# Second layer's values moved into the attention loop, two merges and a half behind the FFN, scale moved from rows to weights

**Trace summary.** How to read it: one execution, slowest core, us unless ns; L and a number is a source line. 1 busy time by engine, 2 the same in 40 slices (tenths; PEclk the granted TensorE clock), 3 DMA queues, 4 the chain that set the end, 5 groups by cost and what they waited for, 6 DMA issues and landing times.

```text
span 164.1 us, 2088 instructions; the slowest of 8 cores (161.9 to 164.1 us)
## 1 busy us (share of the span) xinstructions
PE 150.3 (92%) x741; PEld 99.6 (61%) x741; DVE 91.5 (56%) x162; ACT 86.4 (53%) x133; POOL 28.0 (17%) x45
## 2 busy tenths in 40 slices
PE   5779999699999999999999979899999888998891
PEld 5644547486686575756656544488897435675470
DVE  0243656968974381827475030533756668984653
ACT  3120168454691775939293644378982426687210
POOL 2020010103404011040404910700000151100010
PEclk9978999999999999999999999999999999999999
DMA  4989999999999999979999999995641000000002
GB/s 99 274 295 314 353 347 315 337 331 333 373 333 329 341 339 333 285 242 323 291 327 317 337 313 322 353 337 221 115 174 56 6 0 0 4 0 4 0 0 72
DMA packets 7867, 37.54 MB, mean 229 GB/s; under 512 B 1517, under 2 KB 1582, under 8 KB 4398
## 3 DMA queue, kind: packets, MB, share of 16 engines
q1 hardware_dynamic: 5982, 25.94, 48.6%
q0 software_dynamic: 1728, 11.01, 21.4%
q10 hardware_dynamic: 144, 0.43, 0.8%
HBM read 37.11 MB, written 0.26 MB: 228 GB/s over the span
## 4 chain that ended last, share of the span: by engine, by line
PE 78%; DVE 9%; DMA 6%; ACT 3%; issue 2%; POOL 0%; SPq 0%; DVEq 0%
PE bank L847 23%; PE bank L900 17%; DMA ring<-in_first 6%; PE bank L870 4%; PE bank L986 4%; PE pair L986 4%; PE pair L883 4%; PE bank L969 3%; PE bank L862 2%; PE bank L891 2%; PE bank L1080 2%; PE bank L1056 1%; PE bank L1090 1%; DVE stats L567 1%; PE bank L1069 1%
## 5 line engine op out<-in xcount | busy, mean ns | idle before, releaser
L900 PE MATMUL bank<-ring,oT 128*128 128x512 f32 x48 | 22.4, 596 | 0.0
L585 DVE TENSOR_TENSOR split_lo<-ring,split_hi 128x1024 fp32r<-128x1024 f32 x10 | 12.9, 1328 | 9.9 <-ACT split_hi L451 9.9
L332 POOL TENSOR_TENSOR turned<-rope_a,rope_b 128x512 f32<-128x512 f32 x7 | 9.0, 1292 | 47.2 <-DVE rope_b L614 45.0
L409 ACT ACTIVATE qT<-bank 128x512 f32<-128x512 f32 x8 | 4.8, 598 | 22.5 <-PE bank L862 22.5
L585 DVE TENSOR_TENSOR split_lo<-deep,split_hi 128x1024 fp32r<-128x1024 f32 x8 | 9.4, 1219 | 6.6 <-ACT split_hi L451 6.6
L900 PEld LDWEIGHTS bank<-ring,oT 128*128 128x128 f32 x48 | 8.3, 190 | 7.8 <-issue 7.1
L451 ACT ACTIVATE split_hi<-ring 128x1024 fp32r<-128x1024 f32 x10 | 10.0, 1048 | 1.8 <-DMA ring<-in_wq 1.8
L323 POOL TENSOR_SCALAR rstd<-mv 128x1 f32<-128x1 f32 x4 | 1.2, 296 | 57.0 <-DVE mv L569 57.0
L847 PE MATMUL bank<-split_hi,xnT_hi 128*128 128x512 f32 x28 | 10.8, 490 | 0.0
L627 DVE TENSOR_TENSOR prob<-prob,allowed 128x512 f32<-128x512 f32 x8 | 5.5, 689 | 7.5 <-ACT prob L422 7.5
L847 PE MATMUL bank<-ring,ctxT 128*128 128x512 f32 x16 | 8.9, 697 | 0.6 <-DMA ring<-in_first 0.6
(11 more groups left out here) (186 smaller groups left out, 318.6 us busy)
## 6 DMA issues: line engine op xcount, KB each, us to landing
ring<-in_wo SPq DMA_DIRECT2D x6, 1024.0 KB, 11.0
ring<-in_wq SPq DMA_DIRECT2D x4, 1024.0 KB, 16.5
ring<-in_first SPq DMA_DIRECT2D x6, 512.0 KB, 11.1
deep<-in_wq SPq DMA_DIRECT2D x3, 1024.0 KB, 15.6
gate<-in_gate POOLq DMA_DIRECT2D x3, 1024.0 KB, 11.3
up<-in_up POOLq DMA_DIRECT2D x3, 1024.0 KB, 12.2
down<-in_down POOLq DMA_DIRECT2D x3, 1024.0 KB, 11.6
deep<-in_wo SPq DMA_DIRECT2D x2, 1024.0 KB, 18.3
```

Of the source, the lines that this page charges most:

```text
L332: nc.gpsimd.tensor_tensor(turned[:], rope_a[:], rope_b[:], ALU.add).then_inc(rope_add, 1)
L585: nc.vector.tensor_tensor(split[1][:, m % 2, half], tile_at(n)[:, half], split[0][:, m % 2, half].bitcast(F32), ALU.subtract).then_inc(spl ...
L900: last = nc.tensor.matmul(y_ps, oT[:, g % 2, h, :], w[:, h, :], start=False, stop=(g == NKV - 1 and h == G - 1))
```

**Timings so far.**

| what | us |
|---|---|
| timed, median of 3 | 183.49 |
| timed, lowest and highest | 166.82, 183.57 |
| profiled execution, its own time | 166.02 |
| span of the profiled execution, slowest core | 164.1 |
| spans of the eight cores | 161.9 to 164.1 |
| busy, slowest core: TensorE, VectorE, ScalarE, GpSimd | 150.3, 91.5, 86.4, 28.0 |
| chain that ended last: TensorE, VectorE, DMA, ScalarE | 78%, 9%, 6%, 3% |

**Reference program.**

```python
x = x + L0_xattn(layernorm(x), ctx)          # 32 query heads on 8 key heads of 128, tanh cap, Wo
x = x + L0_ffn(layernorm(x))                 # silu(x @ gate) * (x @ up) @ down, 512 -> 1792 -> 512
x = x + L1_xattn(layernorm(x), ctx, masks)   # 4 patches of 128 columns, 8 heads of 8, softmax, gelu, Wo
x = x + L1_ffn(layernorm(x))                 # x @ (W + sum_e w_e A_e B_e) + bias, 512 -> 512

def L1_xattn(qk, v, masks):                  # einsums over the 128 rows, per patch
    q = Wq @ qk_patch + bq; k = Wk @ qk_patch + bk; val = Wv @ v_patch + bv
    a = softmax(where(mask > 0, q_h^T k_h / sqrt(8), -1e9)); o = gelu(a @ val_h)
    return (Wo @ o + bo) * masks
```

**Modification.** The context, the value weights and their bias are loaded by SyncE right behind the loop's last tile, with a semaphore of their own. TensorE makes the second layer's values in the loop's last step, behind the attention products; VectorE adds the bias behind the FFN's first chunk. Behind the FFN stand the merges of blocks 1 and 3 and half of block 2, and `MERGES` gives the new order. The rows of the second layer are only centred, and the same tile is used for the residual; the scale `rstd` is multiplied into the key and query weights, even blocks on VectorE, odd ones on GpSimd.

```diff
-        merge_ps = [bank[5], bank[0], bank[7], bank[7]]
-        v1_ps, q1_ps, k1_ps = bank[3], [bank[1], bank[5]], bank[6]
+        merge_ps = [bank[5], bank[0], bank[7], bank[2]]
+        MERGES = [0, 1, 3, 2]
+        turn_of = lambda k: MERGES.index(k) + 1
+        v1_ps, q1_ps, k1_ps = bank[7], [bank[1], bank[5]], bank[6]
...
# SyncE
+            sp.dma_start(ctx1[:], io["ctx"]).then_inc(ctx1_in, 16)
+            sp.dma_start(wv1[:], io["wv1_t"]).then_inc(ctx1_in, 16)
+            sp.dma_start(bv1[:], spread(io["bv1"], E1)).then_inc(ctx1_in, 16)
             sp.wait_ge(tile_used, AT["q", NKV - 2] + 1)
             sp.dma_start(gate_s[:, 0:FF], spread(io["gate_s"], FF)).then_inc(gate_s_in, 16)
...
-            sp.dma_start(ctx1[:], io["ctx"]).then_inc(v1_in, 16)
-            sp.dma_start(wv1[:], io["wv1_t"]).then_inc(v1_in, 16)
             sp.dma_start(qk_const[:], io["qk_const"]).then_inc(v1_in, 16)
-            sp.dma_start(bv1[:], spread(io["bv1"], E1)).then_inc(v1_in, 16)
...
# GpSimd
             pool.wait_ge(ln_rstd, 3)
+            pool.wait_ge(small_in, 16 * 3)
+            nc.gpsimd.tensor_scalar(wqk1[:, 1::2, :], wqk1[:, 1::2, :], rstd[:], None, ALU.mult).then_inc(wqk_odd, 1)
...
-            nc.gpsimd.tensor_scalar(x_centred, x, mv[:, 0:1], None, ALU.subtract).then_inc(x_centre_done, 1)
...
# ScalarE
             queries1(1)
+            merged_hi(3)
             exp1(0)
...
             nc.scalar.activation(warm[:], minus_half[:], ACT.Gelu)
-            merged_hi(3)
...
# VectorE
-                if n != 2:
-                    dve.wait_ge(ln_aggr, n + 1)
-                    nc.vector.tensor_scalar(xn[:], rows, mv[:, 0:1], None, ALU.subtract).then_inc(ln_xn, 1)
-                else:
-                    dve.wait_ge(ln_rstd, n + 1)
-                    nc.vector.tensor_scalar(xn[:], rows, mv[:, 0:1], rstd[:], ALU.subtract, ALU.mult).then_inc(ln_xn, 1)
+                dve.wait_ge(ln_aggr, n + 1)
+                nc.vector.tensor_scalar(xn[:], rows, mv[:, 0:1], None, ALU.subtract).then_inc(ln_xn, 1)
...
             hidden_rows(fast, 0)
+            dve.wait_ge(v1_mm, 1)
+            dve.wait_ge(ctx1_in, 16 * 3)
+            dve.wait_ge(v1_ones, GROUPS)
+            # the two bias additions into v1_cols, before in front of merged(1)
...
             layer_norm(2, x)
+            dve.wait_ge(ln_rstd, 3)
+            dve.wait_ge(small_in, 16 * 3)
+            nc.vector.tensor_scalar(wqk1[:, 0::2, :], wqk1[:, 0::2, :], rstd[:], None, ALU.mult).then_inc(wqk_even, 1)
             merged(1)
+            merged(3)
...
             for u in range(H1):
                 shifted(u)
-            dve.wait_ge(w_full, 3)
-            merged(3)
...
# TensorE
+            def values1():
+                pe.wait_ge(ctx1_in, 16 * 3)
+                pe.wait_ge(v_out, 2)
+                for p in range(NP):
+                    last = nc.tensor.matmul(v1_ps[:, p * E1:(p + 1) * E1], ctx1[:, p * P:(p + 1) * P], wv1[:], start=True, stop=True)
+                last.then_inc(v1_mm, 1)
...
                 attend(g)
+                if g == NKV - 1:
+                    values1()
...
             def second_layer():
-                # the same eight instructions of the values stood here
                 merge(1)
+                merge(3)
                 pe.wait_ge(y2_scaled, 1)
                 merge(2, [0])
...
                 scores1([4, 5])
-                pe.wait_ge(merge_out, 1)
-                merge(3, [0])
                 turn_weights(1)
-                merge(3, [1])
                 turn_weights(2)
                 scores1([6, 7])
```

More of the change, by code:

```diff
@@ L139, in build @@
         pT1 = [under[u // HG][:, u % HG * W:(u % HG + 1) * W].rearrange("p (a i) -> p a i", a=NP) for u in range(H1)]
-        o1_cols, result, x_centred = flat(rope_a[:]), flat(turned[:]), flat(o_sb[:].rearrange("p b h c -> p (b h) c"))
+        o1_cols, result, x_centred = flat(rope_a[:]), flat(turned[:]), xn[:]
         o1 = flat(rope_b[:])[:, 0:NP * E1].rearrange("p (b c) -> p b c", c=DH1)
@@ L170, in build @@
          squared, worst, piece_used, flag_mm, flag_set, y2_scaled, v1_mm, v1_zeroed, v1_ones, v1_out, mask_row, seen_set, q1_mm, k1_mm, q1_out, k1_full, s1_mm, top_done, s1_shifted, p1_exp,
-         p1_tr, p1_out, o1_mm, o1_out, o1_tr, sums_inv, o1_done, gelu_done, gelu_tr, gelu_masked, y1_mm, y1T_mm, columns_mm, x_centre_done, y1_biased, shift_set, w_set, lora_set, merge_mm, merge_out, w_full, w_hi_done, w_lo_done, z_mm, z_bias, z_done) = [
+         p1_tr, p1_out, o1_mm, o1_out, o1_tr, sums_inv, o1_done, gelu_done, gelu_tr, gelu_masked, y1_mm, y1T_mm, columns_mm, wqk_even, wqk_odd, ctx1_in, y1_biased, shift_set, w_set, lora_set, merge_mm, merge_out, w_full, w_hi_done, w_lo_done, z_mm, z_bias, z_done) = [
             sem(n) for n in (
@@ L176, in build @@
                 "squared worst piece_used flag_mm flag_set y2_scaled v1_mm v1_zeroed v1_ones v1_out mask_row seen_set q1_mm k1_mm q1_out k1_full s1_mm top_done s1_shifted p1_exp "
-                "p1_tr p1_out o1_mm o1_out o1_tr sums_inv o1_done gelu_done gelu_tr gelu_masked y1_mm y1T_mm columns_mm x_centre_done y1_biased shift_set w_set lora_set merge_mm merge_out w_full w_hi_done w_lo_done z_mm z_bias z_done").split()]
+                "p1_tr p1_out o1_mm o1_out o1_tr sums_inv o1_done gelu_done gelu_tr gelu_masked y1_mm y1T_mm columns_mm wqk_even wqk_odd ctx1_in y1_biased shift_set w_set lora_set merge_mm merge_out w_full w_hi_done w_lo_done z_mm z_bias z_done").split()]
         @dataclass
@@ L385, in _ @@
             pool.wait_ge(ln_rstd, 3)
+            pool.wait_ge(small_in, 16 * 3)
+            nc.gpsimd.tensor_scalar(wqk1[:, 1::2, :], wqk1[:, 1::2, :], rstd[:], None, ALU.mult).then_inc(wqk_odd, 1)
+            pool.wait_ge(wqk_odd, 1)
             pool.wait_ge(v1_mm, 1)
-            pool.wait_ge(ln_xn, 3)
+            pool.wait_ge(v1_in, 16 * 2)
             nc.gpsimd.tensor_copy(gelu1[E1:E1 + 1, :], key_mask[E1:E1 + 1, :]).then_inc(mask_row, 1)
             pool.wait_ge(mask_row, 1)
-            nc.gpsimd.tensor_scalar(x_centred, x, mv[:, 0:1], None, ALU.subtract).then_inc(x_centre_done, 1)
-            pool.wait_ge(x_centre_done, 1)
             pool.wait_ge(merge_out, 1)
-            pool.wait_ge(w_full, 2)
+            pool.wait_ge(w_full, turn_of(2) - 1)
             nc.gpsimd.tensor_tensor(w1[:, 2, :], w1[:, 2, :], o1_cols, ALU.add).then_inc(w_full, 1)
-            pool.wait_ge(w_full, 3)
+            pool.wait_ge(w_full, turn_of(2))
             rstd_of(3)
@@ L537, in merged_hi @@
             def merged_hi(k):
-                act.wait_ge(w_full, k + 1)
+                act.wait_ge(w_full, turn_of(k))
                 nc.scalar.activation(w1_hi[:, k, :], w1[:, k, :], ACT.Copy).then_inc(w_hi_done, 1)
@@ L545, in _ @@
             queries1(1)
+            merged_hi(3)
             exp1(0)
-            act.wait_ge(merge_mm, 3)
+            act.wait_ge(merge_mm, turn_of(2))
             nc.scalar.activation(o1_cols, merge_ps[2], ACT.Copy).then_inc(merge_out, 1)
@@ L695, in merged @@
                 dve.wait_ge(w1_in, 16)
-                dve.wait_ge(merge_mm, k + 1)
+                dve.wait_ge(merge_mm, turn_of(k))
                 nc.vector.tensor_tensor(w1[:, k, :], w1[:, k, :], merge_ps[k], ALU.add).then_inc(w_full, 1)
             def merged_lo(k):
-                dve.wait_ge(w_hi_done, k + 1)
+                dve.wait_ge(w_hi_done, turn_of(k))
                 nc.vector.tensor_tensor(w1_lo[:, k, :], w1[:, k, :], w1_hi[:, k, :].bitcast(F32), ALU.subtract).then_inc(w_lo_done, 1)
@@ L707, in _ @@
             hidden_rows(fast, 0)
+            dve.wait_ge(v1_mm, 1)
+            dve.wait_ge(ctx1_in, 16 * 3)
+            dve.wait_ge(v1_ones, GROUPS)
+            values = v1_ps[:, 0:NP * E1].rearrange("p (a u c) -> p a u c", a=NP, u=H1)
+            bias = bv1[:].rearrange("p (u c) -> p u c", u=H1).unsqueeze(1).to_broadcast([P, NP, H1, DH1])
+            for g in range(GROUPS):
+                heads = slice(g * HG, (g + 1) * HG)
+                nc.vector.tensor_tensor(v1_cols[:, :, heads, COLS // 2 * g:COLS // 2 * g + DH1], values[:, :, heads, :], bias[:, :, heads, :], ALU.add).then_inc(v1_out, 1)
             for c in range(1, LAST):
@@ L722, in _ @@
             nc.vector.tensor_copy(flag[:], bank[6][0:1, 0:1]).then_inc(flag_set, 1)
-            dve.wait_ge(v1_in, 16 * 5)
+            dve.wait_ge(v1_in, 16 * 2)
             nc.vector.tensor_scalar(seen[:], key_mask[:], 0.0, None, ALU.is_gt).then_inc(seen_set, 1)
@@ L783, in _ @@
             merged_lo(1)
-            merged_lo(2)
+            merged_lo(3)
             dve.wait_ge(o1_tr, 1)
@@ L790, in _ @@
             nc.vector.tensor_tensor(o1, blocks[:, :, 0:DH1], sums1_inv[:].unsqueeze(2).to_broadcast([P, NP * H1, DH1]), ALU.mult).then_inc(o1_done, 1)
-            merged_lo(3)
+            merged_lo(2)
             dve.wait_ge(gelu_tr, 1)
@@ L1010, in contract @@
                     pe.wait_ge(w_in["down"][c], 16)
```

(17 more changed lines are left out.)

**After the run.** New time over old: 1.0563, so slower.

The changed kernel is slower: the ratio to the kernel before is 1.0563, 95% interval 1.0495 to 1.063. Over all eight executions the medians are 183.8 us (174.88 to 187.96) and, before, 183.34 us (165.75 to 183.71). Of these the changed kernel's span is 171.6 us in the median (52 spans, 165.2 to 177.6), the kernel before's 163.5 us (94 spans taken beside the experiments, 161.3 to 165.8).

A forecast was written before the change was run, and what follows sets the result against it. It took TensorE's waits to bound the last loop step and VectorE's score steps to become the later bound. +1.6 - 0.15 - 1.0 gave about +0.4 us on 166.8, put at 167.0 us, range 165.3 to 184.5.

The forecast's parts named there:

- how late the loads land: Loop's last step: the three loads land near 98.4 us behind the last output tile; 1.9 us lost, mid estimate 1.6.
- The way to slower: Loop: context lands near 103 us, as late as the gate scales; TensorE stands 6 us, total 172.5 us; slower 0.05.
- The values cost nothing if their operands are in: Loop's last step: value products, 1.10 us, go into TensorE's 1.00 us idle gap and cost about 0.1 us.
- The gain behind the FFN: Second layer: first keys 0.15 us earlier, last turn 1.0 us earlier because the third merge leaves the scores.
- The range: Whole kernel: 165.3 to 184.5 us, reaching over both levels of the earlier executions, 166.8 and 183.5 to 183.6 us.
- forecast of no change over 2%: Whole kernel: likeliest outcome, chance 0.92, with the time put at 167.0 us.

**Why the prediction was wrong, and where it was right.**

The main cause: TensorE, which sets the pace, was made to wait inside the loop's last step for three small loads (context, value weights, bias) that were issued 8 to 10 us earlier into full DMA engines. The last of them, the bias, landed 11 to 18 us after its issue, TensorE stood for 3.2 to 10.4 us on different cores at full clock, its clock fell to half in the wait or right behind it, and the slowest core counts. With the same loads issued some 12 us earlier, the full-clock cores took 163.45 us in the median against 163.5 before the change and 171.6 with it. Why a load issued near 85 us takes that long is not settled.

- **The step that failed: how late the loads land.** The prediction turned the 9.8 us from issue to landing of one 1 MB weight tile into a rate of 0.107 MB per us, let the 0.32 MB of the three loads follow behind it at that rate, near 98.4 us, and put the loss at 1.6 us, below the 1.9 of its own working without a reason. The bias landed at 98.2 us on the best core and near 105 on the worst, and the loop took 6 to 12 us longer. The loads' time to landing was not their bytes over a rate: 256 KB took 12.3 us, 32 KB 13.2 and another 32 KB 18.3 on one core, and the same 32 KB 10.9 on another. The prediction read the kernel before on one core; the metric takes the worst of eight. It also took the backlog of SyncE's queue for the reason. With the loads issued by ScalarE into a queue that held nothing else, TensorE still waited 7.5 and 10.5 us, so that backlog is not needed for the wait.
- **A term that was missing: what follows the wait.** On core 3 the granted clock fell from 1.00 to 0.50 within the wait of 10 us and was back only near 112 us. With the wait filled by dummy transposes, the stretch from the values to the layer norm took 5.98 us instead of 9.27: 3.3 us on top of the 10, and 1.6 us or more on every other core at full clock.
- **The way to slower was the right one, with too small a chance.** It was said that the context could land as late as the FFN's gate scales do, near 103 us, for 172.5 us in all. That is near what happened, with 0.05 given to slower: the context itself was there at 96.8 us on core 3 and the bias came last, at 105, and the changed kernel's two fastest executions took 174.88 and 176.61 us, as the lower clock came on top. The scales were the nearest measured case, a load issued at the same place in the kernel before, and they had taken 15.0 to 17.5 us on the eight cores; the sum should have rested on them.
- **The values cost nothing if their operands are in: right.** With the loads early, the turn of the outputs starts 1.00 us after the attention products, 1.01 before. They fill a gap that was there.
- **The gain behind the FFN: right in sum, not in both parts.** Forecast were 0.15 us in front of the second layer's keys, with the scale rstd ready as before, and 1.0 us among the scores. In front of the keys nothing was gained (6.70 us from the end of the FFN to the first keys, 6.63 before): scaling half of the weights and two merges took VectorE 0.2 us less than what stood there, but rstd was ready 0.27 us later. Among the scores it was 1.2 us. The stage went from 34.65 to 33.55 us. With this half of the change alone, the values back in front of it, it takes 34.2.
- **What was not foreseen: a second reader of late loads.** The FFN's scales were pushed back as well. With the values moved from the loop into the FFN and the loads left where the change put them, VectorE of one core of six waited for the scales until 115.0 us, and the FFN took 28.4 us there, 24.4 to 24.9 on the others and 23.5 before.
- **The range was luck.** Up to 184.5 us, it held the median of 183.8 only because pairs of cores at a lower clock set the time there. They come to the values about 11 us later, when the loads are in, and do not wait. The comparison that counts, 1.056, lies outside the forecast of no change over 2%.

**What to carry to other kernels.**

Before an engine on the critical path is made to wait for a load earlier than it used to, find a load of the kernel before that is issued at the same moment, take its longest time from issue to landing over all cores, and ask for more lead than that: here 17.5 us before, and 18.3 us for the bias after, where the lead was about 8. Do not count on small size to shorten it while the DMA engines are full: here the 32 KB bias took longer than the 256 KB context issued ahead of it. Issue such loads where the engines that use them have slack several times the landing time, and see which loads they push back. Price an idle stretch of TensorE with the clock that it comes back at.

**What the runs showed of the hardware.**

- A 32 KB load spread over 128 partitions took 10.9 to 18.3 us from issue to landing on the full-clock cores of the changed kernel (mean DMA share on its way 0.95 to 1.02), and 18.1 and 21.6 us in ScalarE's otherwise empty queue. Issued about 12 us earlier in the program the same load took 7.7 to 9.1 us (0.81 to 1.00), and on the changed kernel's two cores near clock 0.83, which issue it at 94.7 and 95.8 us, 9.4 and 8.6 us (1.00 and 0.94). The DMA share alone does not tell how late a small load lands.
- On core 0, where TensorE idled for only 3.22 us, its granted clock still fell, and after work had begun again at 98.23 us: 1.00 from 97 to 98 us, 0.96 from 98 to 99 and 0.50 (1.2 GHz) from 99 to 102. From the values to the layer norm that core took 7.55 us, against 5.87 to 5.98 with the wait filled: a wait so short cost its own length and then about 1.6 us in the slower stretch behind it.
